# The last network's weights prepared inside the experts' block, and the first pair's context turned at its end

### Which function is being tuned?

```python
x = x + _L0_xattn_ref(_layernorm(x), ctx, Wq, Wg, bg, Wkv, Wo)      # linear attention, 16 heads, gated
x = x + _L0_ffn_ref(_layernorm(x), ...)                             # 8 experts, top 2, gelu, up to 1408 hidden
x = x + _L1_xattn_ref(_layernorm(x), ctx, mask)                     # softmax attention over the context
x = x + _L1_ffn_ref(_layernorm(x), w1, w2, w3)
...
# the last one, with hidden size 704:
def _activation_quant(x):
    scale = 127.0 / jnp.clip(jnp.max(jnp.abs(x), axis=-1, keepdims=True), 1e-05, None)
    return jnp.clip(jnp.round(x * scale), -128.0, 127.0) / scale
def _weight_quant(w):
    scale = 1.0 / jnp.clip(jnp.mean(jnp.abs(w)), 1e-05, None)
    return jnp.clip(jnp.round(w * scale), -1.0, 1.0) / scale
def _bitlinear(x, w):
    return jnp.einsum('bsi,oi->bso', _activation_quant(x), _weight_quant(w))
h = jax.nn.silu(_bitlinear(x, w1)) * _bitlinear(x, w2)
return _bitlinear(h, w3)
```

### What was edited?

The absolute sums of the three weights go to VectorE in unit 2 of the experts, their total and scales to unit 3, and the rounding to GpSimd in 54 slices of up to 256 columns, one a step from unit 4 on. The rounded second and third weights lie in the buffer of the first raw one, and the turned weights in those of the second and third. They are turned in steps 1 to 6 of the last unit's down projection. The first pair's context is turned at the end of the experts' block, into buffers that hold expert weights until then, and VectorE copies half of the groups, where ScalarE copied all. Sums, rounding and turning leave the last block.

```diff
+        w = mem["w_in"]
+        w_sums, w_scale, w_round0 = sb("w_sums", [P, 3]), sb("w_scale", [P, 3]), sb("w_round0", [P, FJ * D], BF16)
+        w_round = [w_round0[:, :], w[0][:, :].bitcast(BF16)[:, 0:FJ * D], w[0][:, :].bitcast(BF16)[:, FJ * D:2 * FJ * D]]
+        w_summed, w_totalled, w_step, w_scaled, w_rounded = (sem(n) for n in ("w_summed", "w_totalled", "w_step", "w_scaled", "w_rounded"))
+        w_done, w_copied = sem("w_turned"), sem("w_turned_copied")
+        t_done, t_copied, head_done, head_copied = (mem[n] for n in ("t_done", "t_copied", "head_done", "head_copied"))
+        N3 = DC * F2
+        W_COLS = (FJ * D, FJ * D, N3)
+        SLICE = D
+        SLICES = [(i, c, min(c + SLICE, W_COLS[i])) for i in range(3) for c in range(0, W_COLS[i], SLICE)]
+        SUM_UNIT, SCALE_UNIT, ROUND_UNIT = 2, 3, 4
         block = ctx.enter_context(nc.Block())
...
+            def round_slice(q):
+                stage, at = q // len(SLICES), q % len(SLICES)
+                i, c0, c1 = SLICES[at]
+                v = w[i][:, c0:c1]
+                if q == 0:
+                    pool.wait_ge(w_scaled, 1)
+                if stage > 0:
+                    pool.wait_ge(w_rounded, q - len(SLICES) + 1)
+                if stage == 2 and i > 0:
+                    pool.wait_ge(w_rounded, 2 * len(SLICES) + len(SLICES) // 3)
+                if stage == 0:
+                    ins = nc.gpsimd.tensor_scalar(v, v, w_scale[:, i:i + 1], -1.0, ALU.mult, ALU.max)
+                elif stage == 1:
+                    ins = nc.gpsimd.tensor_scalar(v, v, 1.0, ROUND, ALU.min, ALU.add)
+                else:
+                    ins = nc.gpsimd.tensor_scalar(w_round[i][:, c0:c1], v, ROUND, None, ALU.subtract)
+                ins.then_inc(w_rounded, 1)
+
...
             for n in range(NU_E):
                 for j in range(HJ):
+                    q = (n - ROUND_UNIT) * HJ + j
+                    if 0 <= q < 3 * len(SLICES):
+                        round_slice(q)
                     if kind(n) == KIND_S:
...
+            def turn_weights(n):
+
+                i, k, m = n // DC, n % DC, (ps_x, ps_w)[n % 2][:, :].bitcast(BF16)
+                if n == 0:
+                    pe.wait_ge(w_rounded, 3 * len(SLICES))
+                    pe.wait_ge(w_scaled, 1)
+                if n >= 2:
+                    pe.wait_ge(w_copied, n - 1)
+                for j in range(FJ):
+                    rows = min(P, F2 - j * P)
+                    if i < 2:
+                        last = nc.tensor.transpose(m[:, j * P:j * P + rows], w_round[i][0:rows, j * D + k * P:j * D + (k + 1) * P],
+                                                   mem["ident_b"][0:rows, 0:rows])
+                    else:
+                        last = nc.tensor.transpose(m[0:rows, j * P:(j + 1) * P], w_round[2][:, k * F2 + j * P:k * F2 + j * P + rows],
+                                                   mem["ident_b"][:, :])
+                last.then_inc(w_done, 1)
+
...
+            def turn_context(h, c0, n):
+                for c in range(2):
+                    for k in range(DC):
+                        last = nc.tensor.transpose(t_psum(n)[:, c, k, :], mem["ctx_second"][:, h, c0 + c, k * P:(k + 1) * P],
+                                                   mem["ident"][0:SP_, 0:SP_])
+                return last
...
+            def turn_head(n):
+                if n in (0, 2):
+                    pe.wait_ge(mem["second_loaded"][1 + n // 2], 32)
+                if n >= 2:
+                    pe.wait_ge(head_copied[n % 2], n // 2)
+                turn_context(*head(n), n).then_inc(head_done[n % 2], 1)
+
+            def turn_group(g):
+                if g in (0, 4):
+                    pe.wait_ge(mem["second_loaded"][g // 4], 32)
+                if g < 2:
+                    pe.wait_ge(head_copied[g], NF // 2)
+                else:
+                    pe.wait_ge(t_copied[g % 2], g // 2)
+                turn_context(*group(g), g).then_inc(t_done[g % 2], 1)
...
+                if n == SCALE_UNIT:
+                    pe.wait_ge(w_summed, 1)
+                    pe.wait_ge(bi_ready, 1)
+                    nc.tensor.matmul(ps_w[:, P:P + 3], mem["ones"][:, :], w_sums[:, :], start=True, stop=True).then_inc(w_totalled, 1)
                 for j in range(HJ):
+                    if n == NU_E and 1 <= j <= 3 * DC:
+                        turn_weights(j - 1)
...
+            for n in range(NF):
+                turn_head(n)
+            for g in range(NG):
+                turn_group(g)
...
+                    if n == NU_E and 1 <= j <= 3 * DC:
+                        copy_weights(j - 1)
...
+            for n in range(0, NF, 2):
+                act.wait_ge(head_done[0], n // 2 + 1)
+                copy_turned_head(lambda to, cols: nc.scalar.activation(to, cols, ACT.Copy), n)
+            for g in range(0, NG, 2):
+                h, c0 = group(g)
+                act.wait_ge(t_done[0], g // 2 + 1)
+                nc.scalar.activation(mem["ctxT"][h][:, :, c0:c0 + 2, :], t_psum(g).rearrange("p c k s -> p k c s"), ACT.Copy)\
+                    .then_inc(t_copied[0], 1)
...
+            def magnitude(i):
+                if i == 0:
+                    dve.wait_ge(mem["w_loaded"], 80)
+                last = V.tensor_reduce(w_sums[:, i:i + 1], w[i][:, 0:W_COLS[i]], axis=AX.X, op=ALU.add, apply_absolute_value=True)
+                if i == 2:
+                    last.then_inc(w_summed, 1)
+
+            def weight_scales():
+                dve.wait_ge(w_totalled, 1)
+                V.tensor_scalar(mem["w_mean"][:, :], ps_w[:, P:P + 3], 1.0 / (F2 * D), CLIP, ALU.mult, ALU.max).then_inc(w_step, 1)
+                dve.wait_ge(w_step, 1)
+                V.reciprocal(w_scale[:, :], mem["w_mean"][:, :]).then_inc(w_scaled, 1)
...
+                    if n == SUM_UNIT and j in (2, 4, 6):
+                        magnitude(j // 2 - 1)
+                    if n == SCALE_UNIT and j == 3:
+                        weight_scales()
                 if n > 0:
                     results(n - 1)
+            for n in range(1, NF, 2):
+                dve.wait_ge(head_done[1], n // 2 + 1)
+                copy_turned_head(V.tensor_copy, n)
+            for g in range(1, NG, 2):
+                h, c0 = group(g)
+                dve.wait_ge(t_done[1], g // 2 + 1)
+                V.tensor_copy(mem["ctxT"][h][:, :, c0:c0 + 2, :], t_psum(g).rearrange("p c k s -> p k c s")).then_inc(t_copied[1], 1)
...
-            for n in range(NF):
-                transpose_head(n)
-            for g in range(NG):
-                transpose_group(0, 0, g, 0)
-            pe.wait_ge(w_summed, 1)
-            nc.tensor.matmul(hb[1][:, 0:3], mem["ones"][:, :], w_sums[:, :], start=True, stop=True).then_inc(w_totalled, 1)
             norm_transpose(0)
             attention_scores(0, (0,))
             over_pairs(pe, body)
...
-            for n in range(0, NF, 2):
-                act.wait_ge(head_done[0], n // 2 + 1)
-                copy_head(lambda to, cols: nc.scalar.activation(to, cols, ACT.Copy), n)
-            for g in range(NG):
-                copy_group(0, g)
             copy_normT(0)
             over_pairs(act, body)
...
-            def round_weights(i):
-
-                v = w[i][:, 0:N3 if i == 2 else FJ * D]
-                w_link(V.tensor_scalar(v, v, w_scale[:, i:i + 1], -1.0, ALU.mult, ALU.max))
-                w_link(V.tensor_scalar(v, v, 1.0, ROUND, ALU.min, ALU.add))
-                V.tensor_scalar(w_round[i][:, 0:N3 if i == 2 else FJ * D], v, ROUND, None, ALU.subtract).then_inc(w_rounded, 1)
-
...
                     gated(p - 1, 0)
-                if first:
-                    round_weights(0)
...
             V.memset(var[:, 1:2], 1.0).then_inc(var_ready, 1)
-            for n in range(1, NF, 2):
-                dve.wait_ge(head_done[1], n // 2 + 1)
-                copy_head(V.tensor_copy, n)
-            magnitudes()
             add_experts(0, 0, 0)
             norm(0, 0)
-            weight_scales()
             softmax_part(0, 0)
             over_pairs(dve, body)
             for half in range(2):
...
+        raw = [sb(f"raw{i}", [P, W]) for i, W in enumerate((W1, W2, W1, W2))]
+        mem["ctxT"] = [raw[h][:, 0:DC * NG * SP_].rearrange("p (k c s) -> p k c s", k=DC, c=NG) for h in range(2)]
+        mem["cT_back"] = [raw[2 + h][:, 0:DC * NR * NF * Q].rearrange("p (k m c s) -> p k m c s", k=DC, m=NR, c=NF) for h in range(2)]
+        for i, (name, at) in enumerate((("w1T", (1, 0)), ("w2T", (1, FJ * D)))):
+            mem[name] = mem["w_in"][at[0]][:, :].bitcast(BF16)[:, at[1]:at[1] + DC * F2].rearrange("p (k h) -> p k h", k=DC)
+        mem["w3T"] = mem["w_in"][2][:, :].bitcast(BF16)[:, 0:FJ * D].rearrange("p (j d) -> p j d", d=D)
+        for name in ("t_done", "t_copied", "head_done", "head_copied"):
+            mem[name] = [ctx.enter_context(nc.semaphore(f"{name}{m}")) for m in range(2)]
```

(71 more changed lines are left out.)

### What did one profiled run look like?

One profiled execution on the slowest core, in us unless ns is written; L12 is line 12 of the kernel. 1 busy time (PEld: TensorE's weight loads), 2 busy tenths in 40 slices (PEclk: granted clock), 3 DMA queues, 4 the chain that ended last, 5 costly groups with the idle time before them and its releaser, 6 DMA issues. The chain is left out here.

```text
span 1486.4 us, 32673 instructions
## 1 busy us (share of the span) xinstructions
PE 1328.1 (89%) x10643; PEld 1167.2 (79%) x10643; DVE 1139.1 (77%) x2715; ACT 925.6 (62%) x1854; POOL 684.9 (46%) x945
## 2 busy tenths in 40 slices
PE   7899999999999999999536999999987899999994
PEld 7899999999999999999425999999974555555552
DVE  5888888888888888898586677677746577777774
ACT  6788888888888888888414666666633333333331
POOL 3355555555555555556245544444423343343321
PEclk9999999999999999999756999999999899999997
DMA  8678777777777777777027677876648699999960
GB/s 179 171 203 233 213 222 212 209 218 207 228 210 222 213 201 226 211 229 207 14 95 268 235 260 240 264 229 218 208 109 212 180 255 255 255 253 266 237 178 9
DMA packets 173468, 306.63 MB, mean 206 GB/s; under 512 B 13444, under 2 KB 122460, under 8 KB 173401
## 3 DMA queue, kind: packets, MB, share of 16 engines
q1 hardware_dynamic: 165369, 292.42, 67.8%
q0 software_dynamic: 3216, 8.79, 3.1%
q10 hardware_dynamic: 4816, 4.59, 0.9%
HBM read 250.04 MB, written 55.71 MB: 206 GB/s over the span
## 5 line engine op out<-in xcount | busy, mean ns | idle before, releaser
L273 POOL TENSOR_TENSOR ctx_lo<-ctx_first,ctx_hi 125x512 fp32r<-125x512 f32 x192 | 254.5, 1326 | 153.1 <-ACT ctx_hi L513 153.1
L55 PE MATMUL ps_k<-wk_hi,cT_hi 128*128 128x256 f32 x768 | 229.4, 299 | 15.3 <-DVE cT_lo L605 11.4
L629 DVE TENSOR_TENSOR fk_lo<-fk,fk_hi 125x512 fp32r<-125x512 f32 x192 | 177.3, 924 | 57.9 <-ACT fk_hi L521 56.0
L57 PE MATMUL ps_k<-wk_hi,cT_lo 128*128 128x256 f32 x768 | 215.3, 280 | 0.0
L56 PE MATMUL ps_k<-wk_lo,cT_hi 128*128 128x256 f32 x768 | 215.2, 280 | 0.0
L281 POOL TENSOR_TENSOR cT_lo<-cT_in,cT_hi 128x512 fp32r<-128x512 f32 x90 | 120.2, 1336 | 180.2 <-ACT cT_hi L496 180.2
L521 ACT ACTIVATE fk_hi<-fk 125x512 fp32r<-125x512 f32 x192 | 120.6, 628 | 79.1 <-DVE fk L623 78.4
L55 PEld LDWEIGHTS ps_k<-wk_hi,cT_hi 128*128 128x128 f32 x768 | 146.0, 190 | 29.4 <-issue 23.9
L614 DVE STREAM_TRANSPOSE squares<-ctx_first 128x256 f32<-128x256 f32 x360 | 137.0, 416 | 12.8 <-DMA ctxT<-squares 11.1
L57 PEld LDWEIGHTS ps_k<-wk_hi,cT_lo 128*128 128x128 f32 x768 | 146.1, 190 | 0.0
L56 PEld LDWEIGHTS ps_k<-wk_lo,cT_hi 128*128 128x128 f32 x768 | 145.9, 190 | 0.0
(11 more groups left out here) (356 smaller groups left out, 3967.8 us busy)
## 6 DMA issues: line engine op xcount, KB each, us to landing
ctxT<-squares SPq DMA_DIRECT2D x240, 192.0 KB, 3.1
cT_in<-ctxT SPq DMA_DIRECT2D x60, 768.0 KB, 4.7
ctx_first<-in_ctx SPq DMA_DIRECT2D x63, 672.0 KB
cT_back<-ctxT SPq DMA_DIRECT2D x30, 768.0 KB, 5.9
shared<-in_ctx SPq DMA_DIRECT2D x24, 896.0 KB
c_ctx<-in_ctx SPq DMA_DIRECT2D x24, 896.0 KB
wi<-in_L_ffn_Wi SPq DMA_DIRECT2D x14, 1408.0 KB, 8.3
wo<-in_L_ffn_Wo SPq DMA_DIRECT2D x14, 1408.0 KB, 11.8
```

The lines of the kernel that those rows point to most:

```text
L55: nc.tensor.matmul(out, lhs[0], rhs[0], start=start, stop=False)
L57: return nc.tensor.matmul(out, lhs[1], rhs[0], start=False, stop=stop)
L273: nc.gpsimd.tensor_tensor(mem["ctx_lo"][:, j % 3, :, 0:D], rows(j), mem["ctx_hi"][:, j % 3, :, 0:D], ALU.subtract).then_inc(clo_done, 1)
L629: nc.vector.tensor_tensor(fk_lo[:, j % 2], fk[:, j % 2], fk_hi[:, j % 2], ALU.subtract).then_inc(flo_done, 1)
```

### How fast was the old version?

| | |
|---|---|
| median of 3 runs | 1490.07 us (1489.76 to 1492.9) |
| profiled execution | 1488.18 us, span 1486.4 us |
| PE, PEld busy | 89%, 79% |
| DVE, ACT, POOL busy | 77%, 62%, 46% |
| experts, 840 to 1070 us | PE 96 to 100% busy |
| border, 1090 to 1110 us | PE 13.5 of 20 us busy, DMA 8% |
| first pairs, 1110 to 1200 us | DMA share 0.92, 0.72, 0.77 |
| steady pairs, 1200 to 1400 us | PE 92%, DVE 76%, DMA share 0.92 to 0.95, 255 GB/s |

### What was expected?

TensorE was taken as the limit in the experts, a serial chain at the border; -11.5 (first pair) + 4.5 (border) + 2 (sums and slices) = -5 us, so 1485 us from 1490.07 us, range 1478 to 1492 us.

### Faster or slower?

Slower: a run takes 1.6% more time than it did.

The changed kernel takes 1514.53 us in the median (1511.04 to 1523.09, 4 runs) against 1490.62 us; the ratio is 1.0161, 95% interval 1.013 to 1.0191. That is slower by 24 us, where 1485 us and at most 1492 us were forecast. The profiled execution took 1514.36 us, with a span of 1512.6 us against 1486.4 us.

What follows compares the result with a forecast made beforehand.

Steps and rivals of the forecast that it cites:

- a rounding slice of 256 columns: In the experts: 54 slices on GpSimd, about a cast's 0.5 us each, fit beside its casts; 2 us together with the sums.
- strongest way to a slower time: Experts: GpSimd slices delay casts in five units, 2 us or more each, gathers land late: 1494 us; chance of slower 0.15.
- The gain in the first pair: First pair of the attention: rounding and weight turning removed from it, about 11.5 us to win.
- the network that the first pair doesn't have: First pair: 10.0 us too long against steady pairs, and with no network before it, making about 11.5 us to win.
- The border: Between experts and attention: block opens near 1118 us, first scores at about 1128.5 us, 4.5 us later than before.
- The first half: Border: weight turning and context turning come ahead of the last block, whose opening moves from 1109.6 to near 1118 us.
- The second half: Border, from block opening near 1118 us to scores at about 1128.5 us: the sums no longer stand ahead of the gathers.
- The hope that the chain would be shorter without the weight sums: Border: the serial chain to the scores loses the weight sums, 4.85 us in the kernel before.
- Turning the weights: In the experts' last down projection: weight turning joins it, about 2.5 us of TensorE time, an estimate.
- The weight sums: In one unit of the experts: 4.85 us of VectorE, stalling TensorE partly; 2 us together with the slices.

### Why was the prediction wrong?

**The main cause: rounding on GpSimd takes more than twice what the forecast gave it, and more than a step has free.** The forecast took a rounding slice of 256 columns for a cast of the same size, about 0.5 us, concluded that the 54 slices fit beside the casts, and gave 2 us to them and the sums together. That step failed: the slices cost 18.8 us. In the trace of the changed kernel a slice took 1.32 us in the first stage (scale from a tile, and a clip), 1.07 us in the second and 0.84 to 0.93 us in the third. With a cast of 0.39 to 0.5 us, a step of the first stage needs 1.74 us, where a step of the experts took 1.14 to 1.41 us before. GpSimd was busy for 85.36 of the 87 us in which it rounded, and the five units with slices took 90.8 us instead of 72.0 us. That is 18.8 us of the 26.2 us between the two traces, whose medians lie 24 us apart. It was tested twice: the same 54 instructions on 8 columns each, which leaves most of the weights unrounded, brought the units to 72.7 us and the kernel from 1514.5 to 1496.8 us; the full slices, spread over every third step, brought them to 74.2 us and the kernel to 1496.8 us as well. It is thus neither the number of instructions nor a fixed cost of a slice, but the queue that builds up in GpSimd when one step after the other is overfull.

**How the queue reaches TensorE.** The forecast named late casts as its strongest way to a slower time, at 2 us or more in each of five units, with gathers that land late, and gave it 1494 us. The mechanism was right and the size was missed by almost half: 3.8 us a unit in the mean, and unevenly, 7.3, 7.9 and 4.8 us in three of the units and nothing in the two whose steps were the longest. VectorE waited 11.7 us for the casts of the first weights, against 1.6 us before, with ScalarE's gelu behind it in turn. GpSimd also issues the gathers of the expert rows, at the end of its list for a unit. With the list late, TensorE stood 7.5 us for three of them, 4.9 us for the longest. Behind that wait, from 904.70 to 909.00 us, the granted clock was 0.50, the lower of TensorE's two levels (1.2 of 2.4 GHz); the same unit had 1.00 throughout before. TensorE was busy for 15.90 us in this unit instead of 12.95 us, so some of the 18.8 us is slower work and not waiting.

**Contention with VectorE adds to a slice, but does not make it slow.** In the trace with spread slices, the five full slices with no VectorE operation beside them took 1.16, 1.10 and 0.88 us by stage; beside a busy VectorE some rose to 1.6 us in the first stage, and in the changed kernel most of the first stage took 1.39 us. VectorE pays too: for the same 128 instructions it is busy for 63.6 us in the five units instead of 50.6 us, and with slices of 8 columns for 51.3 us. VectorE did the same rounding in the kernel before in nine passes of 1408 or 1536 columns at 0.89 to 1.01 us each, 8.6 us in all; on GpSimd the 54 slices take 58.7 us. The Trainium skill, in GPSIMD Engine Reference, section 4.1 Engine selection, has elementwise work with one input on GpSimd at roughly line rate. These one-input operations don't agree: 4.1 to 5.2 ns a column in the first two stages against 0.62 to 0.68 ns on VectorE, each instruction's fixed cost included, and the measurement decides.

**The gain in the first pair came as forecast.** About 11.5 us were expected from taking rounding and turning out of it; the distance from the first to the second pair's exponentials fell from 30.5 to 18.8 us, 11.7 us. Of the 11.5 us, 1.5 us for the network that the first pair doesn't have were given without a row; they measure 1.7 us, 18.8 us against the 20.5 us of a steady pair. Of the gain, 1.8 us were given back at once: from the second to the third pair every trace of a kernel with the change has 22.4 to 22.6 us where the kernel before has 20.6 us. The traces show where. In each of the six traces with the change, one VectorE instruction in that stretch takes 2.1 to 2.5 us instead of 0.35 to 0.5 us. It starts while GpSimd makes its pass over the mask, 2.2 to 2.5 us long, and ends within 0.3 us of that pass, and what it takes more, 1.8 to 2.0 us, is what the stretch takes more. In the kernel before no instruction of that stretch is so long: in the first trace the pass started 1.7 us behind the start of the turning of the probabilities, in the changed kernel 5.9 us behind it, where it meets VectorE's work on the next rows. GpSimd waited 6.8 us for the mask to land. The DMA engines are full there, share 1.04 with 247 GB/s from 1187 to 1209 us; but the kernel before has 1.00 with 250 GB/s from 1190 to 1210 us too, and why the mask lands late was not tested.

**The border: the first scores were forecast 4.5 us later, measured are 7.7 us.** The forecast had the last block open 8.4 us later, with the turning of the weights and of the context ahead of it, and the way from there to the scores 4.0 us shorter. The first half came near: the last down projection is 3.8 us longer, and the block opens 9.5 us behind the last expert result instead of 5.6 us, since it waits for the turned context. The second half failed: the scores start 14.5 us behind the opening in both kernels. The first exponentials come 1.1 us later still, as the first pair's scores took 8.06 instead of 6.97 us. The hope that the chain would be shorter without the weight sums, 4.85 us in the kernel before, had nothing behind it: in that trace the second gather was issued at 1111.46 us and took 9.4 us to land, until the moment at which the sums ended, so they were hidden. With the slices spread and the turning put back into the last block, where it too hides under the gather, the border is 4.7 us shorter than with the slices spread alone.

**Turning the weights cost 3.8 of these 7.7 us, 2.5 us were estimated.** The estimate was given without a row behind it. Each of the six groups of six transposes takes TensorE 0.58 to 0.63 us, and the last down projection grew from 6.2 to 10.0 us. The weight sums, which with the slices were given 2 us, cost nothing in their own unit, 16.1 us in both kernels; the next unit, with the scales, is 0.3 us longer.

**5 us that no term held.** The stretch up to the first expert result grew from 822.5 and 823.0 us to 827.2 and 828.6 us in two traces each, with the same instructions in it. One reason is shown: the kernel before with nothing but an unused tile of 12 bytes a partition in front, which moves all later tiles by 32 bytes, is slower by 0.34% (0.17 to 0.51%) and has its first expert result at 828.4 us; its stores of turned context take 3.3 us to landing instead of 3.0 to 3.1 us. The Trainium skill, DMA: Bandwidth & Descriptors, section How a descriptor splits into AXI transactions, says that the first transaction of a descriptor which does not start at a multiple of 256 bytes starts at the boundary below, and that the bytes ahead of its start are fetched unused and still cost. That a shift can cost time agrees with this run; no run here shows the transactions. The rest is open, and with it whether the stores are what costs the time: the change adds a tile of the same size in front, and with it moved behind the linear attention's tiles the stores were at 3.0 us again, but the first expert result still came at 827.1 us and the kernel at 1514.6 us. That is one trace, and the runs of the kernel before beside it lie 7.5 us apart, from 1490.3 to 1497.9 us.

**What is left of the idea.** With slices spread and the context turned in the last block, the kernel takes 1494.6 us, ratio 1.001 (0.9995 to 1.0025): 9.4 us saved in the first pairs, 7.6 us paid in the experts (3.8 us for the turning of the weights, 3.5 us for the slices, 0.3 us for the unit of the scales), and 7.6 us lost ahead of the experts, each against the first trace of the kernel before. The sum of these, some 6 us, is more than the medians show; so part of the last term belongs to the single traces.

### What carries over to other kernels?

Price an operation on an engine from a row of the same operation and operands on that engine, and add up what the engine then has in each step, not over the span: GpSimd at 46% busy had room for 59 us of work, but not for 1.3 us in a step that had 0.7 to 1.0 us free. Work that fills a gap goes in at the rate at which the gap comes back; spread three times thinner, the same work cost 3.3 us instead of 18.8 us. Look also at what the engine issues behind the added work: TensorE stood 7.5 us for gathers that were only waiting for their turn on GpSimd. Before work is moved ahead of a border, look at what is issued behind it: a gather that took 9 us to land hid both the sums and the turning.

### What was not expected of the hardware?

- One-input operations on GpSimd with two arithmetic steps are 6.6 to 8.3 times slower by the column than on VectorE here: 256 columns in 1.06 us (two immediates) or 1.16 to 1.39 us (a scale from a tile), 1536 columns in 0.96 to 1.01 us on VectorE. A cast of 256 columns took GpSimd 0.39 to 0.5 us, so the cast says nothing of the others.
- A VectorE instruction of 256 columns that takes 0.35 to 0.5 us took 2.1 to 2.5 us where it ran beside a pass of GpSimd over the mask (128x1500, 2.2 to 2.5 us long), and ended with it. The pair was longer by as much, 1.8 to 2.0 us, in each of six traces.
- A tile of 12 bytes a partition that nothing uses made the kernel 0.34% slower (0.17 to 0.51%), by moving the tiles behind it 32 bytes.
- At the border, a row gather of 128 rows that was issued beside the loads of the next context took 8.8 to 9.9 us to land in nine traces; the gather just ahead of it and of these loads took 3.6 to 4.5 us. That the loads are the reason was not tested.
